# Maxima issued ahead of the q and k moves, more early scatters, rings of eight, and the first expert's rows and up products among the last 14 heads

## The diff under test

In SyncE's queue the move of the odd half's maxima (2b+1) is issued ahead of all moves of q and k of batch b+2, where it stood between the moves of q and those of k. Pool makes 18 scatters instead of 8 before the first q that it finishes in this stretch and 9 instead of 8 before the later ones. Expert 0's rows are transposed at slot 114 instead of 122, into the third bank of the scores' ring, its up products come at slots 118 and 120 instead of 131 and 133, expert 1's rows at 121 instead of 132 and its up products at 128 and 129 instead of 134 and 136; act transpose and down product of expert 0 move from behind the loop to slots 130 and 133. The ids and the weights of the experts have rings of eight instead of four. Batch 6's output projection stands two slots later. The bias operand `bv2` and `pick` have 128 partitions, zero in those that 33 did not hold.

```diff
@@ bias operands and rings
-    bv2 = sb("bv2", [33, D], f32r)
-    pick = sb("pick", [33, P], f32r)
+    bv2 = sb("bv2", [P, D], f32r)
+    pick = sb("pick", [P, P], f32r)
...
-    wcol = sb("wcol", [P, 4, 2], f32)
+    wcol = sb("wcol", [P, BODY, 2], f32)
-    ids = sb("ids", [P, 4, 2], i32)
+    ids = sb("ids", [P, BODY, 2], i32)
@@ places and banks
-                   10: ("q", b + 3), 13 if b < B else 9: ("o", b - 1), 14: ("k", b + 3)}.get(s, (None, 0))
+                   10: ("q", b + 3), 13 if b < B - 1 else 15 if b < B else 9: ("o", b - 1), 14: ("k", b + 3)}.get(s, (None, 0))
-    G0_SLOT, X0_SLOT, UP0_SLOT = HEADS - 16, HEADS - 6, HEADS + 3
+    G0_SLOT, X0_SLOT, UP0_SLOT, UP1_SLOT = HEADS - 16, HEADS - 14, HEADS - 10, HEADS
     def x_bank(i, c):
-        return PB[(S_B[1], T_B[0])[c] if isinstance(i, int) and i == 0 and c < 2 else A_B[0]]
+        return PB[OT_B[1] if isinstance(i, int) and i == 0 and c < 2 else A_B[0]]
+    def at_bank(i, c):
+        return PB[OT_B[1] if isinstance(i, int) and i == 0 and c == 0 else A_B[1]]
@@ SyncE
                 sp.wait_ge(ready, b + 1)
-                if landed is k_in[s] and b >= 2:
-                    maxima_move(sp, 2 * b - 3)
...
         maxima_move(sp, 0)
-        qk_move(2)
         for b in range(B + 1):
+            if 2 * b + 1 < 2 * B:
+                maxima_move(sp, 2 * b + 1)
+            if b + 2 < B:
+                qk_move(b + 2)
             if 2 * b + 2 < 2 * B:
                 maxima_move(sp, 2 * b + 2)
             if b == B - 1:
...
-            if b + 3 < B:
-                qk_move(b + 3)
-            elif 2 * b + 3 < 2 * B:
-                maxima_move(sp, 2 * b + 3)
@@ Pool
-        BEFORE_Q, BEFORE_K = 8, 4
+        BEFORE_Q, BEFORE_K = 9, 4
+        first = 0
         for b in range(3, B):
-            first = (BEFORE_Q + BEFORE_K) * (b - 3)
-            scatter(first, BEFORE_Q)
+            before_q = 2 * BEFORE_Q if b == 3 else BEFORE_Q
+            scatter(first, before_q)
             stage_low("q", b)
-            scatter(first + BEFORE_Q, BEFORE_K)
+            scatter(first + before_q, BEFORE_K)
             stage_low("k", b)
-        first = (BEFORE_Q + BEFORE_K) * (B - 3)
+            first += before_q + BEFORE_K
         scatter(first, TILES * K - first)
@@ TensorE, the slot loop
             elif n == UP0_SLOT:
                 up(0, 0, 0)
-            elif n == UP0_SLOT + 1:
-                pe.wait_ge(exp_ok, HEADS)
-                rows_t(0, 1)
             elif n == UP0_SLOT + 2:
                 up(0, 0, 1)
             elif n == UP0_SLOT + 3:
+                rows_t(0, 1)
+            elif n == UP1_SLOT:
+                pe.wait_ge(exp_ok, HEADS)
                 up(0, 1, 0)
-            elif n == UP0_SLOT + 5:
+            elif n == UP1_SLOT + 1:
                 up(0, 1, 1)
+            elif n == UP1_SLOT + 2:
+                pe.wait_ge(xt_ok, 2)
+                act_t(0, 0)
+            elif n == UP1_SLOT + 5:
+                pe.wait_ge(ot_ok, HEADS // 4)
+                down(0, 0)
...
-        act_t(0, 0)
         rows_t(0, 2)
-        down(0, 0)
@@ VectorE, weights_of
-            wait(y_free, BODY * i + c - 2)
-            nc.vector.tensor_copy(ids[:, s, :], xin[:, s, :, C_TOK].bitcast(i32))
+            wait(y_free, BODY * i + c + 2 - BODY)
+            nc.vector.tensor_copy(ids[:, c % BODY, :], xin[:, s, :, C_TOK].bitcast(i32))
...
```

More of the change, by code:

```diff
@@ L210, in block_kernel @@
     wq_in, w_in0, wo_in, b_in = sem("wqkv_in"), sem("weights_in"), sem("wo_in"), sem("bias_in")
+    bv_set = sem("bias_rows_zeroed")
     wo_hi, wo_lo, top_ok, v_set = sem("wo_high"), sem("wo_low"), sem("largest_ok"), sem("values_padded")
@@ L504, in _ @@
         link(pool.memset(ones[:, :], 1.0))
+        link(pool.memset(raw32(bv2[:, :]), 0.0))
+        pool.sem_inc(bv_set, 1)
         link(pool.memset(raw32(pick[:, :]), 0.0))
@@ L621, in add @@
             for j in range(2):
-                pool.indirect_dma_start(sums[n], bass.IndirectOffsetOnAxis(ap=ids[:, c % 4, j:j + 1], axis=0),
+                pool.indirect_dma_start(sums[n], bass.IndirectOffsetOnAxis(ap=ids[:, c % BODY, j:j + 1], axis=0),
                                         y[:, c % 4, j, :], None, compute_op=ALU.add).then_inc(added[n], 16)
@@ L906, in _ @@
         shared_out(TILES - 1)
-        AT_B, Y_B = A_B[1], OT_B
+        Y_B = OT_B
         def wait(s, v):
@@ L941, in act_t @@
                 for j in range(2):
-                    last = pe.transpose(PB[AT_B][0:FH, (2 * k + j) * P:(2 * k + j + 1) * P],
+                    last = pe.transpose(at_bank(i, c)[0:FH, (2 * k + j) * P:(2 * k + j + 1) * P],
                                         in_=act[:, c % 2, j, k * FH:(k + 1) * FH], identity=ident[:, :])
@@ L1093, in _ @@
         sc.wait_ge(b_in, 48)
-        nc.scalar.activation(bv2[:, :], bv[:, :], ACT.Copy).then_inc(bv_hi, 1)
+        sc.wait_ge(bv_set, 1)
+        nc.scalar.activation(bv2[0:33, :], bv[:, :], ACT.Copy).then_inc(bv_hi, 1)
         logits_t(0)
@@ L1225, in act_high @@
             nc.scalar.activation(aTH[c % 2][:, :, :],
-                                 PB[A_B[1]][0:FH, :].rearrange("p (k n) -> p k n", k=2), ACT.Copy)\
+                                 at_bank(i, c)[0:FH, :].rearrange("p (k n) -> p k n", k=2), ACT.Copy)\
               .then_inc(atH_ok, 1)
@@ L1248, in weighted @@
                 nc.scalar.activation(y[:, c % 4, j, :], PB[OT_B[c % 2]][:, j * D:(j + 1) * D],
-                                     ACT.Copy, scale=wcol[:, c % 4, j:j + 1]).then_inc(y_ok, 1)
+                                     ACT.Copy, scale=wcol[:, c % BODY, j:j + 1]).then_inc(y_ok, 1)
         def step(i, c, first=False, last=False, tail=False):
@@ L1276, in _ @@
             elif n == UP0_SLOT + 1:
+                down_high(0, 0)
+            elif n == UP0_SLOT + 4:
+                rows_high(0, 1)
+            elif n == UP0_SLOT + 6:
+                gate_high(0, 2)
+            elif n == UP1_SLOT:
                 silu(0, 0, 0)
-            elif n == UP0_SLOT + 2:
-                rows_high(0, 1)
-            elif n == UP0_SLOT + 3:
                 silu(0, 0, 1)
-            elif n == UP0_SLOT + 4:
+            elif n == UP1_SLOT + 2:
                 silu(0, 1, 0)
-            elif n == UP0_SLOT + 6:
+            elif n == UP1_SLOT + 3:
                 silu(0, 1, 1)
-                gate_high(0, 2)
-                down_high(0, 0)
+            elif n == UP1_SLOT + 4:
+                act_high(0, 0)
+            elif n == UP1_SLOT + 8:
+                weighted(0, 0)
             for u in slot_uses(n - 2):
@@ L1303, in _ @@
                         .then_inc(a_hi, 1)
-        act_high(0, 0)
         rows_high(0, 2)
@@ L1308, in _ @@
         down_high(0, 1)
-        weighted(0, 0)
         for c in range(2, BODY):
@@ L1631, in act_low @@
             wait(atH_ok, BODY * i + c + 1)
-            low(aTL[c % 2][:, :, :], PB[A_B[1]][0:FH, :].rearrange("p (k n) -> p k n", k=2),
+            low(aTL[c % 2][:, :, :], at_bank(i, c)[0:FH, :].rearrange("p (k n) -> p k n", k=2),
                 aTH[c % 2][:, :, :]).then_inc(at_ok, 1)
@@ L1656, in weights_of @@
             wait(w_step, 2 * BODY * i + 2 * c + 2)
-            nc.vector.tensor_reduce(wcol[:, s, :], wtmp[:, :, :], AX.X, ALU.add).then_inc(wcol_ok, 1)
+            nc.vector.tensor_reduce(wcol[:, c % BODY, :], wtmp[:, :, :], AX.X, ALU.add).then_inc(wcol_ok, 1)
         def step(i, c, first=False, last=False, tail=False):
@@ L1682, in _ @@
             elif n == UP0_SLOT + 1:
+                down_low(0, 0)
+            elif n == UP0_SLOT + 4:
+                rows_low(0, 1)
+                weights_of(0, 1)
+            elif n == UP0_SLOT + 6:
+                gate_low(0, 2)
+            elif n == UP1_SLOT:
                 mul(0, 0, 0)
-            elif n == UP0_SLOT + 3:
                 mul(0, 0, 1)
-            elif n == UP0_SLOT + 4:
+            elif n == UP1_SLOT + 2:
                 mul(0, 1, 0)
-            elif n == UP0_SLOT + 6:
+            elif n == UP1_SLOT + 3:
                 mul(0, 1, 1)
+            elif n == UP1_SLOT + 4:
+                act_low(0, 0)
             for u in [u for u in slot_uses(n - 2) if u[0] == "onT"] + [u for u in slot_uses(n - 1) if u[0] != "onT"]:
@@ L1710, in _ @@
                     ve.sem_inc(a_free, 1)
[L1711 to L1717, removed]
         rows_low(0, 2)
```

## What the kernel has to compute

```python
xn = layernorm(x)                                   # (8, 256, 256)
q, k, v = split(xn @ w_qkv.T + b_qkv)               # 16 heads of 16
attn = softmax(q @ k.T / 4) @ v ; attn = attn @ w_o.T + b_o
scores = softmax(xn @ gate_w.T)                     # 64 experts
w, ids = top_k(scores, 6) ; w = w / (sum(w) + 1e-20)
routed[t] = sum over e in ids[t] of w * ((silu(xn @ g_e.T) * (xn @ u_e.T)) @ d_e.T)
shared = (silu(xn @ sg.T) * (xn @ su.T)) @ sd.T
out = x + attn + routed + shared
```

## Baseline

| what | value |
|---|---|
| time, median of 3 runs | 610.53 us (605.67 to 614.12) |
| the profiled execution | 608.62 us, span 607.0 us |
| mean granted TensorE clock | 0.953 of full speed |
| TensorE (PE) busy | 521.5 us, 86% |
| VectorE (DVE) busy | 446.7 us, 74% |
| ScalarE (ACT) busy | 382.7 us, 63% |
| Pool busy | 378.8 us, 62% |
| bytes moved by DMA | 124.98 MB, mean 206 GB/s |

### Profiler output for the unedited kernel

How to read it: one execution, slowest core, us unless ns; L and a number is a source line. 1 busy time by engine, 2 the same in 40 slices (tenths; PEclk the granted TensorE clock), 3 DMA queues, 4 the chain that set the end, 5 groups by cost and what they waited for, 6 DMA issues and landing times.

```text
span 607.0 us, 13334 instructions
## 1 busy us (share of the span) xinstructions
PE 521.5 (86%) x4058; PEld 453.7 (75%) x4058; DVE 446.7 (74%) x1087; ACT 382.7 (63%) x811; POOL 378.8 (62%) x314
## 2 busy tenths in 40 slices
PE   1786988779999999885789999999999999999930
PEld 1576877756666656552689999999999999999920
DVE  5877889756676766662379888888888888889720
ACT  2356222246666756474468888888888888888820
POOL 2268836343776657773047777777767677777760
PEclk9998999798999989897989999999999999999975
DMA  8999994055696677663079999999999999999857
GB/s 275 311 236 290 267 315 161 1 151 94 158 225 148 166 160 195 218 201 133 17 187 242 241 257 251 247 243 251 254 238 257 249 250 246 245 248 241 161 67 138
DMA packets 89758, 124.98 MB, mean 206 GB/s; under 512 B 9661, under 2 KB 65918, under 8 KB 89460
## 3 DMA queue, kind: packets, MB, share of 16 engines
q1 hardware_dynamic: 66404, 92.19, 53.9%
q0 software_dynamic: 23312, 32.26, 29.0%
HBM read 58.99 MB, written 54.79 MB: 187 GB/s over the span
## 4 chain that ended last, share of the span: by engine, by line
PE 32%; DMA 19%; issue 15%; POOL 13%; DVE 9%; ACT 5%; SPq 3%; POOLq 0%; DVEq 0%; ACTq 0%
PE bank L659 9%; DMA out<-y,ids 8%; PE bank L661 7%; PE bank L660 7%; POOL slot_rows L595 6%; DMA sums<-y,ids 5%; POOL out L622 3%; POOL sums L622 3%; SPq L430 3%; DMA QS<-mTs 2%; PE bank L746 1%; PE bank L921 1%; PE bank L762 1%; DMA base<-x 1%; ACT full L1130 1%
## 5 line engine op out<-in xcount | busy, mean ns | idle before, releaser
L622 POOL DMA_INDIRECT out<-y,ids x64 | 105.3, 1646 | 67.7 <-ACT y L1248 35.4
L622 POOL DMA_INDIRECT sums<-y,ids x64 | 101.3, 1582 | 33.7 <-issue 21.9
L595 POOL DMA_INDIRECT slot_rows<-XE,posi x96 | 93.3, 972 | 35.2 <-issue 35.2
L1564 DVE TENSOR_REDUCE mx<-bank 128x2 f32<-128x512 f32 x128 | 84.7, 689 | 36.2 <-PE bank L730 29.2
L1193 ACT ACTIVATE EX<-bank 128x512 f32<-128x512 f32 x128 | 72.1, 601 | 41.1 <-PE bank L746 40.5
L659 PE MATMUL bank<-GH,xTH 128*128 128x352 f32 x256 | 93.6, 366 | 0.8 <-DVE xTL L1341 0.8
L661 PE MATMUL bank<-GH,xTL 128*128 128x352 f32 x256 | 83.0, 324 | 0.0
L660 PE MATMUL bank<-GL,xTH 128*128 128x352 f32 x256 | 82.4, 322 | 0.0
L659 PE MATMUL bank<-DH,aTH 88*128 88x256 f32 x256 | 74.3, 290 | 6.8 <-DVE aTL L1341 6.3
L661 PE MATMUL bank<-DH,aTL 88*128 88x256 f32 x256 | 72.4, 283 | 0.0
L660 PE MATMUL bank<-DL,aTH 88*128 88x256 f32 x256 | 72.3, 283 | 0.0
(11 more groups left out here) (162 smaller groups left out, 1407.0 us busy)
## 6 DMA issues: line engine op xcount, KB each, us to landing
raw<-wgu SPq DMA_DIRECT2D x64, 352.0 KB
slot_rows<-fill SPq DMA_DIRECT2D x64, 272.0 KB, 6.8
xin<-slot_rows SPq DMA_DIRECT2D x64, 272.0 KB, 4.8
raw<-wd SPq DMA_DIRECT2D x64, 176.0 KB
QS<-qhi SPq DMA_DIRECT2D x32, 128.0 KB
KS<-khi SPq DMA_DIRECT2D x32, 128.0 KB
sums<-fill SPq DMA_DIRECT2D x9, 256.0 KB, 5.9
base<-x SPq DMA_DIRECT2D x4, 512.0 KB, 8.9
```

The source lines that it names most:

```text
L595: pool.indirect_dma_start(xs_d, bass.IndirectOffsetOnAxis(ap=posi[:, i:i + 1], axis=0), XE[:, i // K, :], None).then_inc(scat_in, 16)
L622: pool.indirect_dma_start(sums[n], bass.IndirectOffsetOnAxis(ap=ids[:, c % 4, j:j + 1], axis=0), y[:, c % 4, j, :], None, compute_op=ALU.a ...
L1564: nc.vector.tensor_reduce(mx[:, b % 2, :, h], s_bank(n)[:, :] .rearrange("p (j n) -> p j n", j=2), AX.X, ALU.max, negate=True)\
```

## A guess before measuring

The kernel was taken as bound by a queue of waits, with TensorE working in order and stopping for transfers, not by one engine. Terms of 5, 3 and 1 us, 9 us off 610.5, gave about 602 us, range 593 to 611.

## Timing with the edit

The edit cost 2.2% of the run time.

The changed kernel takes 621.94 us (615.87 to 627.33, four runs) against 609.81 us (605.67 to 614.12) for the kernel before: 1.0225 times, with a 95% interval of 1.0158 to 1.0292. The profiled execution is its fastest, 615.87 us with a span of 614.2 us, so the two traces, with spans of 614.2 and 607.0 us, show 7 of the 12 us that lie between the medians.

A forecast was written before the change was run, and what follows sets the result against it.

The forecast's parts named there:

- first and largest term: TensorE's weight queue: six waits for the maxima, 7.5 us, mostly go with the maxima issued ahead of q and k; about 5 us.
- The rival named in advance: Pool, with little time to spare, stages q or k late and early up products delay last exponentials: about 614 us; no separate chance.
- The other terms, 3 and 1 us: Earlier scatters cut TensorE's wait for rows from 6.94 to 4: 3 us; two up products moved among the heads: 1 us.

## Looking back

### Why the prediction was wrong

It forecast 602 us, 9 us faster; measured were 621.94 against 609.81 us, 1.0225 times (1.0158 to 1.0292). The step that failed is the first and largest term, 5 us for TensorE's waits for the row maxima: "Issued ahead of the twelve q and k moves they should mostly be in time: about 5 us". These waits went, but what the moves of q and k lose behind the maxima was put at nothing, and it cost 16.7 us where all terms together were to bring 9.

- **Main cause.** SyncE issues its DMAs in program order and stands still at the first whose input is not ready. The new order puts the move of the odd half's maxima ahead of the moves of q and k for the batch after next. In a traced batch of the kernel before, q's moves went out 0.5 us behind the store of the base (a batch's attention sum, stored once per batch), and the maxima were finished only 4.7 us behind it; so q's moves filled a time in which SyncE would otherwise have waited. Now it does wait: its waits for the maxima grew from 35.3 to 64.6 us, nine each from 120 to 320 us. With the new order alone in the old kernel it took 623.84 against 610.85 us (1.0223, 1.0148 to 1.0298); with the old order alone put back in the new kernel it took 605.27 us, 16.7 us less than the 621.94 us of the full change.
- **How it reaches the end.** In the batch that lost most the first move of q starts 9.5 us behind the store of the base instead of 0.5, and the last of k 17.5 instead of 9.3; in the other three that move q the first starts 7.0 to 8.5 us behind. Two steps then wait: ScalarE must not overwrite the staging buffer of q until the moves from it have landed (9.3 us in five waits), and TensorE's scores for the row maxima, 17 heads ahead of the exponentials, need q and k of the coming batch (9.8 us in six waits). Neither wait was there before. Both engines work in order, so the exponentials of other heads stand behind them, and so do the next maxima, which were finished 8.2 instead of 4.7 us behind the store. Five batches took 109.2 us instead of 101.7, and 101.0 us with the old order put back. With the old order the first routed add started at 304.8 instead of 319.5 us; 3.3 of these 14.7 us arise before the first scatter, where the order is the same, and no run explains them.
- **A slower clock behind a stop has a part in it.** Behind a stop of 1.78 us TensorE ran the next products at half pace. The kernel after, stretches around that stop (stretch, length, busy PE, PEld, DVE, ACT, POOL, granted clock, DMA share, GB/s):

```profile
186.00:193.05 7.05, 6.05 (x58) 4.67 (x56) 3.66 (x9) 3.89 (x10) 4.70 (x5) 1.00 1.07 214
193.05:194.85 1.80, 0.04 (x1) 0.00 (x1) 1.17 (x2) 0.93 (x2) 1.19 (x3) 1.00 0.36 117
194.85:198.30 3.45, 3.42 (x16) 3.05 (x16) 0.69 (x1) 0.00 (x0) 1.77 (x2) 0.55 0.56 197
198.30:206.00 7.70, 7.62 (x84) 5.28 (x84) 5.22 (x11) 5.80 (x14) 4.45 (x5) 0.98 0.18 63
```

  And two products on either side of it, from TensorE's timeline of the same kernel:

```profile
191.19 0.28 PE L664 MATMUL bank<-WSH,OnTH 128*128 128x256 f32 x1
191.31 0.28 PE L665 MATMUL bank<-WSL,OnTH 128*128 128x256 f32 x1
...
194.88 0.51 PE L735 MATMUL bank<-KS,QS 48*128 48x256 f32 x2 [1.78 <-issue]
...
196.12 0.41 PE L664 MATMUL bank<-XH,WSH 128*128 128x256 f32 x1
196.34 0.41 PE L665 MATMUL bank<-XL,WSH 128*128 128x256 f32 x1
```

  The granted clock of the 3.45 us behind the stop is 0.55, close to the lower of its two levels (1.2 of 2.4 GHz), and products of 256 columns follow each other every 0.21 instead of 0.12 us: the twelve behind this stop cost some 1.1 us more, an estimate from these two spacings. The Trainium skill, "TensorE: Matmul & The Clock Gate", section "HAM oscillation — how this bites in real kernels", tells of a kernel in which TensorE waits about 3 to 5 us for DMA between pieces of work and starts each piece at the slow clock. The trace agrees behind this stop, though it was shorter, with 0.55, but not behind every one: after a stop of 1.70 us in front of the same scores, at 240.71 us, the granted clock was 1.00 (240.20 to 260.80 us). The kernel before has such stretches too, so the part is small: over the five batches the granted clock was 0.97 in the kernel before, 0.97 in the kernel after and 0.98 with the old order put back, and TensorE's busy time 95.0, 95.8 and 91.6 us. Of the 7.5 us that the batches lost, about 1 is longer busy time; against the old order put back it is about 4 of 8.2. The rest is standing still.
- **What the price of the waits left out.** The trace before showed TensorE waiting for the maxima six times, 7.5 us in its weight queue, and the prediction took most of that as the gain. The waits did go. But the term was the change of one wait, and the queue behind the moved DMA was not followed: nothing was set for the q and k moves that now came later. The trace before told that the maxima were not ready when the moves of q began: in the traced batch VectorE's step that finishes them ends at 192.45 us, 4.2 us behind the first move of q (188.28 us). Nor did twelve moves stand ahead of these maxima, but the six of q alone.
- **The rival named in advance** was Pool: q or k staged late, and up products that hold back the last heads. It gave the right sign for a wrong reason, and at 614 us fell short of what was lost. In the kernel after, Pool still waited for ScalarE in front of all but one of its five q steps (8.3 us in four waits), and with scatters and up products kept and the old order put back the kernel took 605.27 us.
- **The other terms, 3 and 1 us,** had the right sign. With scatters and up products kept and the old order put back the last scatter starts at 258.75 instead of 279.60 us, and TensorE's wait for the rows shrinks from 6.94 to 5.19 us, where 4 were forecast. All of the change but the order is worth 610.85 − 605.27 = 5.6 us, with an interval of 0.9797 to 0.9997 times that reaches down almost to nothing. How the scatters, the early rows and up products and the smaller edits (wider bias operands, one projection moved) share it was not tried apart. The rings alone in the old kernel make no difference that can be measured (1.0009, 0.9971 to 1.0048), as the prediction held; its reason, that TensorE shows nothing of the waits they loosen, was not quite so, as TensorE's idle time from 330 to 570 us fell from 3.5 to 1.0 us.
- **What stays open.** Of the 9.5 us in front of q, 7.8 are the standing queue and 1.3 the issue of the maxima, by the trace; a run meant to separate them (q held back, maxima still behind it) took 636.2 us for another reason, 26.3 us of waits for maxima. With the new order alone in the old kernel, 7.0 of the 13.4 us between the traces arise behind the first routed add (304.6 instead of 297.6 us), where nothing was moved. The profiles of the full change also differ by 3 us ahead of the first head, where the order is the same; the granted clock from 70 to 90 us was 0.83 in the profile after and 1.00 in the profile before, and no run ties that to the change: it was 0.91 in the old kernel with q held back, which ahead of the heads is the kernel before.

### What to carry to other kernels

Before a DMA is moved ahead in a queue that issues in order, look at when its input is ready and at what stands behind it: a move that must wait holds back all that follows, and a wait in front of one engine is only worth what the other waits leave. A place that suggests itself is behind everything that is ready earlier, as soon as the own input is there; of the orders tried here the one with the maxima between q and k was the fastest. Put the parts of a many-sided change in one at a time: all of this one but the order was worth about 5.6 us, and the order hid that with a loss of 16.7 us (both by medians).

### What the runs showed that was not expected

- Holding q back until the maxima were ready, and sending it ahead of them, cost more than sending the maxima first: 636.2 against 623.84 us. Moves of q of about 4 us issue time ahead of a small DMA turned 6.1 us of TensorE's waits for it into 26.3 us, and the granted clock of five batches fell from 0.97 to 0.86.
- TensorE, 59.63 of 60 us busy in the routed stretch, could be freed of waits without a measured gain: with the rings of eight alone it idled 1.0 instead of 3.5 us from 330 to 570 us and started its last product 10.3 us earlier, but Pool's last add came only 4.9 us earlier, and the time was the same (1.0009 times, 0.9971 to 1.0048).
